# Attention's weighted sums written transposed, with the row sums and the gate factors on TensorE

## The chip, the cores and the metric

The kernel runs on one core of a Trainium2 chip. The metric is device microseconds of one execution, measured on the chip; the median of three runs stands for a kernel. One further execution is profiled, and all views of the profile below come from that one.

## What is computed

One decoder layer in float32 over 32 batches of 128 tokens with 128 features. The part that changes is the gated self-attention of the first block:

```python
qkv = einsum('bnf,fe->bne', x, w_qkv)            # 16 heads of 64
sim = 50 * tanh((q * 64**-0.5) @ k.T / 50)       # 128 x 128 per head
attn = softmax(where(causal, -max, sim))
out = attn @ v                                   # 128 x 64 per head
out = out * sigmoid(x @ w_gates)                 # one gate per token and head
x = layernorm(x + concat_heads(out) @ w_out)
```

After it come a cross-attention against 77 context rows (16 heads of 8, with a mask, biases and a layernorm) and a feed-forward part with eight experts, of which each token uses the one with the highest router probability, then a last layernorm.

## The kernel before, in words

The program is written by hand, engine by engine: each engine has its own list of instructions, and the engines wait for one another through semaphores, so the order on each engine is the order in the code. All five lists run through the same software pipeline, `run_steps`. In step n the self-attention of batch n runs, the cross-attention of batch m = n-1, the rest of the cross-attention and the second layernorm of batch r = n-2, and, ahead of time, the projections of q and k for a coming pair of batches and of v for batch n+1. In every fourth step (`r in GROUP_OF`) the router of four batches runs as well. The expert tiles follow after the last steps (`fill` and `REST`); they are not touched.

TensorE's order in a step n: `scores(0)`; the second half of the cross-attention's transposes for batch r (`transpose_probs(1, r)`, line 1244); `project_qk(0)` and `project_qk(1)` (line 1195); one transpose of `xrec8` (line 1259), which waits until VectorE has copied those transposes out (`xpT_b_kept`); `scores(2)` (line 1155); the cross-attention's weighted sums (line 1270); the transpose of `x1` (line 1276); `project_qk(2)`; the output product and three projections of the cross-attention (lines 1281 to 1289); `weigh(0)` (line 1225); the cross-attention's scores (line 1308); three matmuls of the projection of v (line 1210); `weigh(1)`; a transpose (line 1322); `project_qk(3)`; the gates (line 1332); two matmuls of the second half of v; eight transposes of `attn` (line 1339); [router]; the last matmul of v; `project_out` (line 1234); `transpose_probs(0, m)`.

`weigh(half)` takes a head's 128x128 probabilities as stationary operand and moves that head's v, 64 columns and a column of twos beside them, so that column 64 of the result is twice the row sum. Query rows lie on partitions. VectorE then takes the reciprocal of the sums (`over_sums`, line 773), multiplies with one plus the tanh of the gates (`with_gates`, line 779) and scales (`normalise`, line 784) into `attn`. TensorE transposes `attn`, ScalarE copies it out as `attnT` (line 671), and `project_out` multiplies with w_out.

VectorE's order in a step: copies of the cross-attention's transposes (line 821), `x1` (line 826), copies of q or k (`keep_qk`, line 765), copies and products for the cross-attention (lines 837 to 867), `over_sums(0)`, `with_gates(0)`, `normalise(0)`, line 878 (the second layernorm's output), `masked(0)` and `masked(1)` (line 791), `minimum(0)` (line 799), `shift(0)` (line 804), `masked(2)`, `masked(3)`, the three instructions of half 1, `minimum(1)`, `shift(1)`, the copy of x2T (line 904), `xsums` (line 811, each after ScalarE's exponential of line 657), the reciprocal of line 815, and the first layernorm's statistics (lines 946 to 950). ScalarE computes tanh and exp of the scores, copies v, half of q and k, and `attnT`; GpSimd masks causally (line 411).

Of the kernel before, what the change touches and what calls it, by code (L numbers as in the profile page):

```python
# [47 lines left out]
HEAD_W = DH + 1  # L48
# [93 lines left out]
def decoder_layer(nc, x, xT, ctxT, mask, w_qkv, w_gates, w_out, wq, bq, wk, bk, wv, bv, wo, bo,  # L142
# [4 lines left out]
    with ExitStack() as ctx:  # L147
# [12 lines left out]
        wg_sb = sb("wg_sb", [P, H])  # L160
        wout_sb = sb("wout_sb", [P, NCH, P])
# [25 lines left out]
        v1 = [sb(f"v1{u}", [P, H, HEAD_W]) for u in range(2)]  # L187
        probs = [sb(f"probs{g}", [P, 4, P]) for g in range(4)]
        gate_t = [sb(f"gate_t{u}", [P, H]) for u in range(2)]
        rsum = sb("rsum", [P, 2, 4])  # L190
        rgate = sb("rgate", [P, 2, 4])
        attn = sb("attn", [P, INNER])
# [84 lines left out]
        qk_kept, qk_b_kept = sem("qk_kept"), sem("qk_b_kept")  # L277
        scores_ready, tanh_done, exp_done, causal_done = (
            sem("scores_ready"), sem("tanh_done"), sem("exp_done"), sem("causal_done"))
        av_ready, attn_kept = sem("av_ready"), sem("attn_kept")  # L280
        attnT_ready, attnT_kept = sem("attnT_ready"), sem("attnT_kept")
# [36 lines left out]
        N_POOL_CONST = 21  # L318
# [90 lines left out]
        def _(pool):  # L409
# [26 lines left out]
            for u in range(2):  # L436
                const(pool.memset(v1[u][:, :, DH:HEAD_W], 2.0))
# [113 lines left out]
        def _(act):  # L551
# [50 lines left out]
            def step(q, v):  # L602
# [32 lines left out]
                def keep_v(half):  # L635

                    if has(n, -1, B - 2):
                        at_least(act, v_ready, 2 * (n + 1) + half + 1)
                        nc.scalar.copy(v1[1 - u][:, 8 * half:8 * half + 8, 0:DH],  # L639
                                       ps[:, 7, :].rearrange("p (h d) -> p h d", d=DH)).then_inc(v_kept, 1)  # L640

                def keep_qk(j):

                    if has(n, -2, B - 3):
                        at_least(act, qk_ready, 4 * (n + 2) + j + 1)
                        nc.scalar.copy((qT, kT)[u][1 - v // 2][:, 2 * j:2 * j + 2, :],
                                       ps[:, 6, :].rearrange("p (c t) -> p c t", c=2)).then_inc(qk_b_kept, 1)
# [4 lines left out]

# [10 lines left out]
                fill(n, "scores_a")  # L663
                keep_v(0)
                if has(n, 1, B):
                    exped_x(0)
                keep_qk(3)
                if has(n, 0, B - 1):
                    for k in range(2):
                        at_least(act, attnT_ready, 2 * n + k + 1)  # L670
                        nc.scalar.copy(attnT[:, 4 * k:4 * k + 4, :],  # L671
                                       ps[:, k, :].rearrange("p (c i) -> p c i", c=4)).then_inc(attnT_kept, 1)
                if has(n, -1, B - 2):
                    at_least(act, gates_ready, n + 2)
                    nc.scalar.activation(gate_t[1 - u][:], ps[:, 3, 0:H], ACT.Tanh, scale=0.5).then_inc(gates_kept, 1)
# [27 lines left out]
        def _(dve):  # L703
            S, X, R, G = Chain(dve, dve_s, 5), Chain(dve, dve_x, 4), Chain(dve, dve_r, 1), Chain(dve, dve_g, 11)
# [44 lines left out]
            def step(q, v):  # L749
# [10 lines left out]
                def keep_qk(j):  # L760

                    if has_qk:
                        at_least(dve, qk_ready, 4 * (n + 2) + j + 1)
                        dst = (qT, kT)[u][1 - v // 2]
                        dve.tensor_copy(dst[:, 2 * j:2 * j + 2, :],
# [653 lines left out]
```

## Time and profile before

| what | value |
|---|---|
| median of 3 runs | 793.87 us (793.79 to 794.97) |
| the profiled execution, its own time | 791.5 us |
| its span, first to last instruction | 789.8 us |
| mean granted TensorE clock | 0.963 of full speed |
| busy: TensorE / weight loads / VectorE / ScalarE / GpSimd | 90% / 80% / 71% / 48% / 33% |

Busy time is the time in which an engine executes; time waiting on a semaphore is not in it. Neighbouring instructions of one engine overlap by a little, so the pace of an engine is read from start to start, and the duration in a row is longer than that pace. A kernel's own median and its profiled execution differ by some 0.3% here.

### The profile page before, as it was taken

How to read it: one execution, taken by the hardware profiler on the slowest of the kernel's cores; microseconds unless marked ns; L12 is line 12 of the kernel's file. 1: busy time of each engine (PE TensorE's matmuls, PEld its weight loads, DVE VectorE, ACT ScalarE, POOL GpSimd, SP SyncE). 2: the span in 40 equal slices, each digit the busy share in tenths (PEclk: the TensorE clock that was granted, in tenths of full speed). 3: DMA queues.
4: the chain of work that ended last, by engine and by line, in shares of the span. 5: the costliest groups of instructions: out<-in, count | busy, mean ns of one | idle time of the engine just before them, and what ended most of it. 6: DMA issues, size and time to landing. Idle time of an engine off the chain costs nothing.

```text
span 789.8 us, 19337 instructions
## 1 busy us (share of the span) xinstructions
PE 709.6 (90%) x6815; PEld 634.0 (80%) x6815; DVE 560.6 (71%) x1626; ACT 379.7 (48%) x801; POOL 257.4 (33%) x455
## 2 busy tenths in 40 slices
PE   5999999999999999999999999999999888777993
PEld 4888888888888888888888888888888776777993
DVE  3377777777877777777777777778777756666663
ACT  4655554555455545554555355444554433454551
POOL 2222221323232322332332223232322321264775
PEclk9999999999999999999999899999999966899998
DMA  8100000000000000000000000000000003354660
GB/s 223 44 8 15 4 15 6 17 10 17 10 17 10 17 10 18 11 16 10 17 10 17 11 14 13 16 10 10 17 10 10 17 2 88 96 168 125 180 170 17
DMA packets 34196, 29.60 MB, mean 37 GB/s; under 512 B 9530, under 2 KB 27690, under 8 KB 34105
## 3 DMA queue, kind: packets, MB, share of 16 engines
q1 hardware_dynamic: 26216, 13.89, 6.8%
q10 hardware_dynamic: 5616, 10.23, 4.5%
q0 software_dynamic: 2272, 4.27, 1.6%
q8 instruction: 57, 0.93, 0.5%
q14 instruction: 35, 0.28, 0.1%
HBM read 22.95 MB, written 5.87 MB: 36 GB/s over the span
## 4 chain that ended last, share of the span: by engine, by line
PE 63%; DVE 26%; issue 5%; POOL 1%; ACT 1%; DMA 1%; POOLq 0%; DVEq 0%; ACTq 0%; SPq 0%
PE ps L1195 9%; PE ps L1155 9%; PE ps L1234 8%; PE ps L1225 8%; PE ps L1244 7%; DVE logits L791 6%; PE ps L1270 4%; DVE lowest L799 4%; DVE logits L804 4%; PE ps L1339 4%; DVE attn L784 4%; PE ps L1092 3%; PE ps L1106 3%; DVE rgate L779 1%; PE ps L1210 1%
## 5 line engine op out<-in xcount | busy, mean ns | idle before, releaser
L1225 PEld LDWEIGHTS ps<-v,probs 128*128 128x128 f32 x1024 | 124.4, 196 | 5.6 <-DVE attn L784 1.8
L1225 PE MATMUL ps<-v,probs 128*128 128x65 f32 x1024 | 124.9, 276 | 0.8 <-DVE attn L784 0.5
L411 POOL TENSOR_SCALAR_AFFINE_SELECT probs<-probs 128x512 f32<-128x512 f32 x128 | 81.3, 658 | 58.7 <-ACT probs L616 58.7
L610 ACT ACTIVATE probs<-ps 128x512 f32<-128x512 f32 x128 | 69.5, 595 | 64.0 <-PE ps L1155 64.0
L639 ACT COPY v<-ps 128x512 f32<-128x512 f32 x64 | 38.0, 593 | 119.0 <-PE ps L1210 118.9
L537 POOL COPY xrec<-xrec 128x128 f32<-128x128 f32 x32 | 9.2, 286 | 261.5 <-DVE xrec L815 261.5
L1195 PE MATMUL ps<-x_hi,w_hi 128*128 128x256 f32 x256 | 80.6, 315 | 8.9 <-DVE w_lo L1052 8.1
L657 ACT ACTIVATE logits<-logits 128x616 f32<-128x616 f32 x64 | 46.7, 730 | 63.8 <-DVE logits L804 63.8
L1155 PE MATMUL ps<-qT,kT 64*128 64x128 f32 x1024 | 75.3, 287 | 0.6 <-ACT b1T L565 0.6
L616 ACT ACTIVATE probs<-probs 128x512 f32<-128x512 f32 x128 | 73.8, 632 | 0.0
L1234 PEld LDWEIGHTS ps<-wout_sb,attnT 128*128 128x128 f32 x512 | 66.2, 207 | 8.0 <-ACT attnT L671 7.5
L1195 PE MATMUL ps<-x_hi,w_lo 128*128 128x256 f32 x256 | 72.6, 284 | 0.0
L1195 PE MATMUL ps<-x_lo,w_hi 128*128 128x256 f32 x256 | 72.5, 283 | 0.0
L1155 PEld LDWEIGHTS ps<-qT,kT 64*128 64x128 f32 x1024 | 62.9, 189 | 10.0 <-issue 8.0
L1234 PE MATMUL ps<-wout_sb,attnT 128*128 128x128 f32 x512 | 70.6, 295 | 0.1
L1244 PE MATMUL ps<-ident,logits 128*77 128x128 f32 x512 | 69.0, 279 | 0.0
L591 ACT ACTIVATE hidT<-ps,b1T 128x128 f32<-128x128 f32 x156 | 44.5, 367 | 46.1 <-PE ps L1092 46.1
L1339 PE MATMUL ps<-ident,attn 128*128 128x128 f32 x256 | 36.7, 289 | 31.9 <-DVE attn L784 31.9
L1339 PEld LDWEIGHTS ps<-ident,attn 128*128 128x128 f32 x256 | 28.8, 146 | 45.6 <-DVE attn L784 45.6
L811 DVE TENSOR_REDUCE xsum<-logits 128x8 f32<-128x616 f32 x64 | 50.5, 789 | 15.5 <-ACT logits L657 15.5
L1244 PEld LDWEIGHTS ps<-ident,logits 128*77 128x77 f32 x512 | 58.0, 149 | 3.6
L1195 PEld LDWEIGHTS ps<-x_hi,w_hi 128*128 128x128 f32 x256 | 51.0, 199 | 9.8 <-issue 8.1
(179 smaller groups left out, 1571.8 us busy)
## 6 DMA issues: line engine op xcount, KB each, us to landing
w<-in_W ACTq DMA_DIRECT2D x39, 256.0 KB
trow<-scratch SPq DMA_DIRECT2D x39, 66.0 KB, 2.2
xT_sb<-in_xT SPq DMA_DIRECT2D x16, 128.0 KB, 2.2
x_sb<-in_x SPq DMA_DIRECT2D x32, 64.0 KB, 1.9
w_sb<-in_W SPq DMA_DIRECT2D x4, 512.0 KB, 6.5
wqkv_sb<-in_w_qkv SPq DMA_DIRECT2D x3, 512.0 KB, 5.3
ctx_sb<-in_ctxT SPq DMA_DIRECT2D x32, 38.5 KB, 1.8
scratch<-nobody_row SPq DMA_DIRECT2D x8, 132.0 KB, 2.7
```

The source lines that it names most:

```text
L411: return pool.affine_select(out=out_ap, in_=in_ap, pattern=pattern, compare_op=op, fill=fill, base=base, channel_multiplier=cm)
L610: nc.scalar.activation(probs[g][:], ps[:, g % 2, :].rearrange("p (h i) -> p h i", h=4), ACT.Tanh, scale=1.0 / (DH ** 0.5 * SOFTCAP)).then_ ...
L616: nc.scalar.activation(probs[g][:], probs[g][:], ACT.Exp, scale=SOFTCAP).then_inc(exp_done, 1)
L657: nc.scalar.activation(logits[:, heads, :], logits[:, heads, :], ACT.Exp, scale=-1.0).then_inc(xexp_done, 1)
L791: dve.scalar_tensor_tensor(logits[:, 4 * g:4 * g + 4, :], ps[:, 2 + g, 0:4 * S2].rearrange("p (h k) -> p h k", h=4), -(XD ** -0.5), mask_s ...
L811: X.mark(dve.tensor_reduce(xsum[:, heads], logits[:, heads, :], AX.X, ALU.add))
L1155: last = mm(ps[:, w, k * P:(k + 1) * P], kT[v // 2][rows, h // 2, at], qT[v // 2][rows, h // 2, at], start=True, stop=True)
L1195: last = mm(ps[:, bank, c * 2 * P:(c + 1) * 2 * P], ws[a][:, e:e + P], xs[b][pair][:], start=(t == 0), stop=(t == 2))
L1225: last = mm(ps[:, w, k * HEAD_W:(k + 1) * HEAD_W], probs[g][:, k, :], v1[u][:, head_of(g, k), :], start=True, stop=True)
L1234: last = mm(ps[:, 6, 0:P], attnT[:, c, :], wout_sb[:, c, :], start=(c == 0), stop=(c == NCH - 1))
L1244: last = tr(ps[0:S2, 2 + g, k * P:(k + 1) * P], logits[:, 4 * g + k, :], ident[:])
L1339: last = tr(ps[:, w, c * P:(c + 1) * P], attn[:, (4 * w + c) * P:(4 * w + c + 1) * P], ident[:])
```

## The change

The stationary and the moving operand of `weigh` trade places: a head's v (128x64) is stationary, in one of two column tiles of TensorE, and its probabilities are moved, so the result is already transposed: features on partitions, queries along the free axis. The eight transposes of `attn` go. The row sums come from matmuls of their own, `sum_probs`, with a 128x32 stationary operand that is zero but for a column of twos; they leave all 16 heads' sums in one 128x128 region. VectorE takes one reciprocal and one product over that region. `spread_factors` brings the factors to the partitions of each head with matmuls of 32 rows, into four PSUM banks; ScalarE copies the weighted sums to SBUF meanwhile, and `normalise` multiplies the two. The four copies of q and k all go to ScalarE. The gates are computed transposed. In the step's order, `project_qk(3)` and `sum_probs` come before the cross-attention's scores, both halves of `weigh` and `spread_factors` behind them, `project_out` behind the first half of v. On VectorE all four `masked` come before `normalise`, `minimum` and `shift` behind it.

```diff
+            const(pool.memset(sum_cols[:], 0.0))
+            const(pool.memset(spread[:], 0.0))
...
+            for g in range(4):
+                const(pool.memset(sum_cols[:, g, g:(g + 1 if g < 3 else 32)], 2.0))
+            heads = spread[:].rearrange("p b (w d) -> p b w d", d=DH)
+            for k in range(4):
+                const(select(heads, heads, [[-2, 2], [-1, 2], [0, DH]], ALU.not_equal, base=-32 * k, cm=1, fill=1.0))
+                settle()
...
+                def keep_qk(j):
+
+                    if has(n, -2, B - 3):
+                        at_least(act, qk_ready, 4 * (n + 2) + j + 1)
+                        nc.scalar.copy((qT, kT)[u][1 - v // 2][:, 2 * j:2 * j + 2, :],
+                                       ps[:, 2 + j % 2, :].rearrange("p (c t) -> p c t", c=2)).then_inc(qk_kept, 1)
+
                 if has(n, 0, B - 1):
                     capped(0)
                     capped(1)
                     exped(0)
                     exped(1)
+                keep_qk(0)
+                keep_qk(1)
...
                 keep_qk(2)
-
+                keep_qk(3)
...
                 fill(n, "scores_a")
+                if has(n, 0, B - 1):
+                    at_least(act, y_kept, n)
+                    for half in range(2):
+                        at_least(act, av_ready, 2 * n + half + 1)
+                        nc.scalar.copy(attnT[:, 4 * half:4 * half + 4, :],
+                                       ps[:, half, :].rearrange("p (c i) -> p c i", c=4)).then_inc(av_kept, 1)
                 keep_v(0)
+                if has(n, -1, B - 2):
+                    at_least(act, gates_ready, n + 2)
+                    nc.scalar.activation(gate_t[1 - u][:], ps[:, 3, 0:P], ACT.Tanh, scale=0.5).then_inc(gates_kept, 1)
                 if has(n, 1, B):
                     exped_x(0)
...
+                def over_sums():
+
+                    at_least(dve, sums_ready, n + 1)
+                    S.mark(dve.reciprocal(rsum[:], ps[:, 6, 0:P]))
+
+                def with_gates():
                     dve.wait_ge(gates_kept, n + 1)
                     S.need()
-                    S.mark(dve.scalar_tensor_tensor(rgate[:], g, 1.0, rsum[:], ALU.add, ALU.mult))
+                    dve.scalar_tensor_tensor(rgate[:], gate_t[u][:], 1.0, rsum[:], ALU.add,
+                                             ALU.mult).then_inc(rgate_done, 1)
 
                 def normalise(half):
-                    dst = attn[:, 512 * half:512 * half + 512].rearrange("p (k g d) -> p g k d", g=2, d=DH)
-                    S.need()
-                    dve.tensor_tensor(dst, av_out[:, :, :, 0:DH],
-                                      rgate[:].unsqueeze(3).broadcast_to([P, 2, 4, DH]),
-                                      ALU.mult).then_inc(attn_kept, 1)
+                    at_least(dve, spread_ready, n + 1)
+                    at_least(dve, av_kept, 2 * n + half + 1)
+                    dve.tensor_tensor(attnT[:, 4 * half:4 * half + 4, :], ps[:, 2:6, half * P:(half + 1) * P],
+                                      attnT[:, 4 * half:4 * half + 4, :], ALU.mult).then_inc(attn_kept, 1)
...
                 if has_s:
-                    over_sums(0)
-                    with_gates(0)
-                    normalise(0)
-
+                    over_sums()
+                    with_gates()
+
+                if has_x:
+                    masked(0)
+                    masked(1)
...
                 if has_x:
-                    masked(0)
-                    masked(1)
+                    masked(2)
+                    masked(3)
+                fill(n, "scores_a")
+
+                if has_s:
+                    normalise(0)
+                    normalise(1)
+
+                if has_x:
                     minimum(0)
                     shift(0)
...
-                    elif j == 2:
-                        at_least(pe, y_kept, n)
-                        if n < 1:
-                            at_least(pe, qk_b_kept, 2 * (n + 2))
-                    elif j == 3:
-                        at_least(pe, qk_b_kept, 2 * (n + 2) + 1)
+                    else:
+                        at_least(pe, qk_kept, 4 * (n + 2) + j - 1)
...
+                def sum_probs():
+
+                    at_least(pe, y_kept, n)
+                    for g in range(4):
+                        at_least(pe, causal_done, 4 * n + g + 1)
+                        for k in range(4):
+                            last = mm(ps[32 * k:32 * k + 32, 6, 0:P], sum_cols[:, g, :], probs[g][:, k, :],
+                                      start=(g == 0), stop=(g == 3))
+                    last.then_inc(sums_ready, 1)
+
                 def weigh(half):
...
-                    for w in range(2):
-                        g = 2 * half + w
-                        at_least(pe, causal_done, 4 * n + g + 1)
-                        for k in range(4):
-                            last = mm(ps[:, w, k * HEAD_W:(k + 1) * HEAD_W], probs[g][:, k, :],
-                                      v1[u][:, head_of(g, k), :], start=True, stop=True)
+                    for k in range(4):
+                        for w in range(2):
+                            g = 2 * half + w
+                            h = head_of(g, k)
+                            last = mm(ps[DH * w:DH * w + DH, half, k * P:(k + 1) * P],
+                                      v1[u][:, DH * h:DH * h + DH], probs[g][:, k, :], start=True, stop=True)
                     last.then_inc(av_ready, 1)
 
+                def spread_factors(half):
+
+                    if half == 0:
+                        pe.wait_ge(rgate_done, n + 1)
+                        if has_x:
+                            at_least(pe, xscores_kept, 4 * m + 4)
+                        elif has_qk:
+                            at_least(pe, qk_kept, 4 * (n + 3))
+                    for k in range(4):
+                        rows = slice(32 * k, 32 * k + 32)
+                        last = mm(ps[:, 2 + k, half * P:(half + 1) * P], spread[rows, half, :], rgate[rows, :],
+                                  start=True, stop=True)
+                    if half:
+                        last.then_inc(spread_ready, 1)
+
                 def project_out(half):
-                    at_least(pe, attnT_kept, 2 * n + half + 1)
-                    if has_qk:
-                        at_least(pe, qk_b_kept, 2 * (n + 3))
+                    at_least(pe, attn_kept, 2 * n + half + 1)
...
                 fill(n, "y2")
+                project_qk(3)
                 if has_s:
-                    weigh(0)
+                    sum_probs()
...
+                if has_s:
+                    weigh(0)
+                    weigh(1)
+                    spread_factors(0)
+                    spread_factors(1)
                 fill(n, "scores_a")
                 fill(n, "scores_b")
                 for t in range(3):
                     project_v(0, t)
                 if has_s:
-                    weigh(1)
+                    project_out(0)
+                    project_out(1)
...
-                    mm(ps[:, 3, 0:H], xT_sb[next_x][:, half_x], wg_sb[:], start=True, stop=True).then_inc(gates_ready, 1)
-                project_v(1, 0)
-                project_v(1, 1)
-                if has_s:
-                    at_least(pe, attn_kept, 2 * n + 2)
-                    for w in range(2):
-                        for c in range(4):
-                            last = tr(ps[:, w, c * P:(c + 1) * P], attn[:, (4 * w + c) * P:(4 * w + c + 1) * P],
-                                      ident[:])
-                        last.then_inc(attnT_ready, 1)
+                    mm(ps[:, 3, 0:P], wg_rows[:], xT_sb[next_x][:, half_x], start=True, stop=True).then_inc(gates_ready, 1)
+                for t in range(3):
+                    project_v(1, t)
...
-                project_v(1, 2)
-                if has_s:
-                    project_out(0)
-                    project_out(1)
```

## Rows read from the trace of the kernel before

**Rows 1.** The page's first part: busy us, share of the span, instructions.

```profile
PE 709.6 (90%) x6815; PEld 634.0 (80%) x6815; DVE 560.6 (71%) x1626; ACT 379.7 (48%) x801; POOL 257.4 (33%) x455
```

**Rows 2.** Windows from one L1259 to the next: length, busy time by engine, PE clock.

```profile
335.70:355.10 19.40, 18.40 (x189) 16.25 (x188) 14.56 (x37) 9.95 (x20) 5.84 (x11) 1.00 0.06 17
355.10:376.40 21.30, 19.67 (x206) 17.51 (x204) 16.71 (x52) 10.21 (x21) 6.05 (x11) 1.00 0.04 10
434.70:459.10 24.40, 22.76 (x206) 20.67 (x204) 16.81 (x52) 10.34 (x21) 6.06 (x11) 0.86 0.03 8
```

**Rows 3.** Timeline of TensorE, 300 to 325 us: start, us, line, operation, count, idle before.

```profile
300.56 1.90 PE L1225 MATMUL ps<-v,probs 128*128 128x65 f32 x16
302.39 0.80 PE L1308 MATMUL ps<-k_exp,q1T 32*128 32x308 f32 x8
303.12 0.50 PE L1210 MATMUL ps<-w_hi,x_hi 128*128 128x512 f32 x1
...
303.92 1.89 PE L1225 MATMUL ps<-v,probs 128*128 128x65 f32 x16
...
308.33 1.09 PE L1339 MATMUL ps<-ident,attn 128*128 128x128 f32 x8 [0.99 <-DVE attn L784]
...
309.66 2.05 PE L1234 MATMUL ps<-wout_sb,attnT 128*128 128x128 f32 x16
...
314.46 0.36 PE L1195 MATMUL ps<-x_hi,w_hi 128*128 128x256 f32 x1
...
315.97 0.27 PE L1259 MATMUL ps<-ident,xrec 128*128 128x128 f32 x1
316.17 1.16 PE L1155 MATMUL ps<-qT,kT 64*128 64x128 f32 x16
317.26 1.08 PE L1270 MATMUL ps<-xprobsT,v_exp 77*32 77x128 f32 x32
318.27 0.33 PE L1276 MATMUL ps<-ident,x 128*128 128x128 f32 x1
...
319.99 1.90 PE L1225 MATMUL ps<-v,probs 128*128 128x65 f32 x16
```

**Rows 4.** Timeline of VectorE, 298 to 322 us, the same columns.

```profile
302.49 0.21 DVE L773 RECIPROCAL rsum<-ps 128x8 f32<-128x8 f32 x1 [0.21 <-PE ps L1225]
...
303.01 0.69 DVE L784 TENSOR_TENSOR attn<-ps,rgate 128x512 f32<-128x512 f32 x1
303.61 0.34 DVE L878 TENSOR_SCALAR kept_rows<-y,mv,rstd 128x128 f32<-128x128 f32 x1
303.87 0.85 DVE L791 SCALAR_TENSOR_TENSOR logits<-ps,mask_sb 128x308 f32<-128x308 f32 x2
304.76 0.80 DVE L799 TENSOR_REDUCE lowest<-logits 128x8 f32<-128x616 f32 x1
305.59 0.80 DVE L804 TENSOR_TENSOR logits<-logits,lowest 128x616 f32<-128x616 f32 x1
...
309.73 0.28 DVE L904 COPY x2T<-ps 128x128 f32<-128x128 f32 x1
...
311.30 0.80 DVE L811 TENSOR_REDUCE xsum<-logits 128x8 f32<-128x616 f32 x1 [0.59 <-ACT logits L657]
...
313.00 0.18 DVE L950 BATCH_NORM_AGGREGATE mv<-bn 128x2 f32<-128x6 f32 x1
314.31 1.28 DVE L821 COPY xprobsT<-ps 77x512 f32<-77x512 f32 x2 [1.12 <-PE ps L1244]
```

**Rows 5.** Groups by line and form: busy us, mean ns of one, idle before.

```profile
L657 ACT ACTIVATE logits<-logits 128x616 f32<-128x616 f32 x64 | 46.7, 730 | 63.8 <-DVE logits L804 63.8
L815 DVE RECIPROCAL xrec<-xsum 128x16 f32<-128x16 f32 x32 | 8.1, 253 | 1.1
L962 DVE RECIPROCAL kept_rows<-r_sum 128x4 f32<-128x4 f32 x7 | 1.2, 171 | 0.0
```

More of the change, by code:

```diff
@@ L160, in decoder_layer @@
         wg_sb = sb("wg_sb", [P, H])
+        wg_rows = sb("wg_rows", [P, P])
+        sum_cols = sb("sum_cols", [P, 4, 32])
+        spread = sb("spread", [P, 2, P])
         wout_sb = sb("wout_sb", [P, NCH, P])
@@ L186, in decoder_layer @@
         kT = [sb(f"kT{k}", [P, NCH, 2 * P]) for k in range(2)]
-        v1 = [sb(f"v1{u}", [P, H, HEAD_W]) for u in range(2)]
+        v1 = [sb(f"v1{u}", [P, INNER]) for u in range(2)]
         probs = [sb(f"probs{g}", [P, 4, P]) for g in range(4)]
[L189 to L192, printed above, removed]
+        gate_t = [sb(f"gate_t{u}", [P, P]) for u in range(2)]
+        rsum = sb("rsum", [P, P])
+        rgate = sb("rgate", [P, P])
         attnT = sb("attnT", [P, NCH, P])
@@ L317, in decoder_layer @@
         N_FIRST, N_OTHER, N_FFN = 2, 10, NFC
[L318 removed]
+        N_POOL_CONST = 30
         N_DVE_CONST = 5
@@ L638, in keep_v @@
                         at_least(act, v_ready, 2 * (n + 1) + half + 1)
[L639 to L647, printed above, removed]
+                        nc.scalar.copy(v1[1 - u][:, 512 * half:512 * half + 512], ps[:, 7, :]).then_inc(v_kept, 1)
                 if not has(n, 0, B - 1):
@@ L663, in step @@
                 fill(n, "scores_a")
+                if has(n, 0, B - 1):
+                    at_least(act, y_kept, n)
[3 more added lines that the diff above has]
+                                       ps[:, half, :].rearrange("p (c i) -> p c i", c=4)).then_inc(av_kept, 1)
                 keep_v(0)
+                if has(n, -1, B - 2):
+                    at_least(act, gates_ready, n + 2)
+                    nc.scalar.activation(gate_t[1 - u][:], ps[:, 3, 0:P], ACT.Tanh, scale=0.5).then_inc(gates_kept, 1)
                 if has(n, 1, B):
                     exped_x(0)
[L667 to L675, printed above, removed]
                 keep_v(1)
@@ L881, in step @@
                 if has_x:
-                    masked(0)
-                    masked(1)
+                    masked(2)
[5 more added lines that the diff above has]
+                if has_x:
                     minimum(0)
                     shift(0)
-                fill(n, "scores_a")
-                if has_x:
-                    masked(2)
-                    masked(3)
-                if has_s:
-                    over_sums(1)
-                    with_gates(1)
-                    normalise(1)
-                if has_x:
-                    minimum(1)
-                    shift(1)
                 fill(n, "scores_b")
@@ L904, in step @@
                     dve.tensor_copy(x2T[:, r % 4, :], ps[:, 2, 0:P]).then_inc(x2T_kept, 1)
+                if has_x:
+                    minimum(1)
+                    shift(1)
                 fill(n, "x2T")
@@ L1323, in step @@
                 fill(n, "x2T")
-                project_qk(3)
                 if has_v:
```

58 lines of the change are left out of this document (22 added, 36 removed).

## The prediction

> **What bounds the kernel now.** I read the page's busy shares first, then cut the span into windows from one transpose of `xrec8` to the next, which come once a step, and then laid one window's timelines of TensorE and VectorE side by side. TensorE is busy 90% of the span, VectorE 71% [rows 1]. The windows say how a step goes: 19.4 us at full clock, of which TensorE is busy 18.4 and VectorE only 14.6; a router step takes 21.3, and VectorE has 15 more instructions and 2.2 us more work in it [rows 2]. From 53.8 to 618.2 us there are 28 such windows, 21 plain ones (19.4 to 19.7 us but for one of 20.3) and 7 with a router. Three router windows are longer, 22.8, 22.8 and 24.4 us, and these are the ones in which the granted clock lies under 1 (0.93, 0.93, 0.86; the longest is shown).
>
> The timeline tells what a plain window is made of: TensorE goes from group to group with one hole of 0.99 us, before the eight transposes of `attn`, ended by `normalise` [rows 3]. So the step is TensorE's own work plus one wait for VectorE: weigh(0) to the next weigh(0) is 319.99 - 300.56 = 19.43 us.
>
> **What goes and what comes on TensorE.** Gone are two groups of `weigh` (1.90 and 1.89 us), the transposes (1.09) and the hole (0.99): 5.87 us with the ends of the rows [rows 3]. New are four things.
> - `sum_probs`: 32 instructions (a float32 matmul is two) in four 32-column tiles, the shape of line 1270, which takes 318.27 - 317.26 = 1.01 us for 32 [rows 3].
> - `weigh` in two 64-column tiles: 32 instructions. No row shows this shape. Bounds: 0.032 us each as in four tiles (1.0 us), or 0.128 each as in full-width `project_out` (16 in 2.05 us; 4.1 us). The nearest row is the scores, two tiles side by side in the other direction: 16 in 317.26 - 316.17 = 1.09 us, 0.068 each. I take 2.2 us.
> - `spread_factors`: 16 instructions in four 32-row tiles. Bounds 0.5 us (0.032 each) and 1.1 us (0.068). Line 1308 has these tiles with 308 columns moving: 8 in 0.73 us, so 0.091 each and by columns 0.038. I take 0.6.
> - The gates move 128 columns in place of 16, some 0.1 us.
>
> That is 3.9 for 5.9: TensorE alone would do a step in about 17.5 us. The forecast depends on whether anything lets it.
>
> One row speaks of tile shapes: the lone full-width transpose at 315.97 holds the engine 0.20 us until the scores in half-height tiles begin, against 0.114 for a matmul of the old `weigh` (16 in 302.39 - 300.56 = 1.83) [rows 3], so I add 0.1 us per change of shape on the path. The Trainium skill has a stricter rule (TensorEngine Tiling (Array Packing), Key Properties): a change of tiling mode drains TensorE. The trace shows no hole at such a change in [rows 3], only this slower pace.
>
> **VectorE, the new path.** Three of its four big blocks only change places. What is new in kind is the reciprocal: before, two of 128x8; now one of 128x128. Its price can be read. 16 columns take 253 ns and 4 columns 171 ns [rows 5], 6.8 ns a column, where a plain operation of VectorE takes about 1 ns a column (from its start to the next one's a `masked` of 308 columns takes 0.43 us, line 878 with 128 takes 0.26 [rows 4]). From the start of a reciprocal of 8 to `normalise` it is 303.01 - 302.49 = 0.52 us; 120 more columns add 0.82 us to the reciprocal and 0.13 to the product, 1.47 in all. Bounds of the reciprocal: steepest slope of the rows 7.8 ns (202 ns at 8 columns by [rows 4] against 171 at 4), so 1.13 us; from below, if only the plain 1 ns a column were paid, 0.33. I take 1.02 since two forms lie on that slope. The Trainium skill (VectorE: DVE Perf Modes, Walkthrough: the 8-slice pipeline in each mode) states that a reciprocal is an iterative divide with a repeat count of 8. At its 0.96 GHz that is an estimate of 8.3 ns a column and 1.2 us for this one, 0.18 more a step; the rows lie a little below it.
>
> Now follow VectorE from the moment the sums are in PSUM, start to start [rows 4], each row overlapping the next by about 0.08:
> - reciprocal and product 1.47, less 0.08 since `masked` need not wait for them: 1.39;
> - four `masked` and line 878 between them: two pairs of 0.89 and 0.26, and 0.01 to land: 2.05 (the score matmuls, 0.73, are done by then);
> - `spread_factors` may start only now, since it writes the banks that `masked` has read: 0.6 on TensorE, 0.1 for the tiles, 0.2 to land: 0.92 with the wait. `weigh` ends 0.73 + 2.2 = 2.9 us after `sum_probs`, the last `masked` 0.2 + 1.39 + 2.05 = 3.6, so TensorE stands still for 0.7;
> - `normalise` twice 0.60, `minimum` 0.83, `shift` 0.72: 2.75;
> - the copy of x2T, 0.20, for which TensorE first has to finish `project_out` (0.2 of waiting), `minimum` 0.83, `shift` 0.72: 1.95;
> - `xsums(0)` and the wait for the second exponential (0.73 [rows 5] behind `shift(1)`): 0.90 to the start of `xsums(1)`; 313.00 - 311.30 = 1.70 to the statistics' last instruction, 0.10 to the next, the two copies of line 821 1.28, 0.06 to release TensorE: 4.04.
>
> Sum 13.10 us. Then TensorE waits at `xrec8`'s transpose for exactly those copies, and from there to the sums it does 319.99 - 315.97 = 4.02 us (xrec8's transpose to the cross-attention's projections), `project_qk(3)` 0.79 (half of 315.97 - 314.46 and a first-matmul delay) and `sum_probs` 1.01, and 0.20 to land: 6.02. The loop is 19.12 us, 0.31 under the 19.43 of before. So VectorE's half of the loop takes what TensorE saved: it was covered by TensorE's work before, now TensorE stands at `spread_factors` (0.7 us), shortly before `transpose_probs(0)` (0.3, ScalarE's exponential behind the later `shift(0)`) and at `xrec8` (0.2). TensorE's own way from `spread_factors` round to that transpose is nearly as long: spread 0.7, v 0.80 (303.12 to 303.92), a wait of 0.17 for `normalise(0)`, `project_out` to `project_qk(1)` 315.97 - 309.66 = 6.31, transpose and gates 0.33, v 0.80, the 0.3: 9.4, against VectorE's 9.66.
>
> A router step puts its 2.2 us of VectorE work [rows 2] fully on this path, and 0.15 for landing: 21.4 to 21.5 us, against 21.3 before, where some of it lay beside TensorE's work.
>
> **What costs nothing.** The two copies of q and k that leave VectorE stood in front of its wait for TensorE's line 1270, so they give nothing. On ScalarE two copies more fall beside TensorE's matmuls: it is busy 10 of 19.4 us [rows 2]. Behind them stand tanh and exp of the second scores, which start when `scores(2)` ends, later than those copies; if that cover went, each 0.1 us there would delay `sum_probs`. `keep_qk(3)` is awaited by the score matmul of group 1, and `sum_probs` (1.01 us) lies between. GpSimd's nine more constants run while the weights are loaded and split. No DMA is added or moved past another.
>
> **The sum.** 21 plain windows at -0.31: -6.5 us; 7 router windows at +0.15: +1.0; prologue, the first two and last steps and the expert tiles at nothing, since they hold the same work. 791.5 - 5.5 = 786.0 on the profiled execution's scale; the median of the runs is 2.4 above that execution, so 788.4 us, 0.7% faster. Changes within 0.2% (1.6 us) can't be told from none here.
>
> **Rivals.**
> 1. *The saving arrives* (11%): the wide reciprocal costs little (0.33), and `weigh` overlaps it. Then the loop loses another 0.7 us, plain steps go to 18.4, and 28 windows at about -0.95 give 767 us. For it speaks only that TensorE was the bound; against it the two slopes of the reciprocal.
> 2. *`weigh` in column tiles does not run side by side* (8%): at 0.128 each it takes 4.1 us, ends 1.2 us after the last `masked`, and the loop is 20.3: 28 windows at +0.9 give 819 us. It adds from 2.9 us on and undoes the gain at 3.2. Against it: line 1270 runs four column tiles side by side.
> 3. *Each change of tile shape empties TensorE* (15%), as the skill's rule quoted above has it. In the loop there are three more (sums, spread, v behind it). By the length of a lone matmul's row, 0.27 us each [rows 3], that is 0.8 a step where I counted 0.1: the loop comes to about 19.8, 28 windows at +0.4 plus the routers' +1 give 806 us. For it: the slower pace at 315.97.
> 4. *The clock falls in more router steps* (14%). There TensorE will wait another 1.1 us in front of the router's placing matmuls, for the one-hot marks that VectorE makes behind the later `shift(1)`. A fall costs up to 3.1 us (24.4 against 21.3 [rows 2]); four more falls of 3.1 cancel the gain and end near 800 us.
> 5. *No measurable change* (12%): the reciprocal at its upper slope and the spread at 1.1 us take the 0.31 back: 794 us.
>
> **Chances.** Forecast 40%: its own range is 781 to 792 us. Faster by over 0.2%: the forecast and rival 1, 0.51. Within 0.2%: 0.13. Slower: 0.36, rivals 2, 3 and 4 almost whole. The range reaches from the forecast's lower end with some of a cheaper spread (777) to rival 3 (806); rivals 1 and 2 stay outside.
>
> **What would show it.** In the profile after: plain windows of about 19.1 us with VectorE busy over 80% of them; a reciprocal 128x128 of 1.0 us; `spread_factors` preceded by about 0.7 us of waiting for VectorE's `masked`, `xrec8`'s transpose by a short wait for line 821's copies; no hole of 1 us in front of transposes. Plain windows near 18.4 would show rival 1, a `weigh` over 2.9 us rival 2, groups that start late after a change of tiles rival 3, more router windows with a clock under 1 rival 4. What would make the prediction wrong altogether is a wait in VectorE's half of the loop that I have not seen, since every 0.1 us in it is worth 2.8 us.

## The result, and the profile after

The changed kernel takes 773.17 us (median of 4 runs, 770.63 to 777.84) against 793.83 (4 runs, 793.51 to 794.97). The ratio is 0.974, with a 95% interval of 0.970 to 0.979: 2.6% faster. The forecast was 788.4 us with a range of 777 to 806, so the sign is right, and the time lies under the range. The profiled execution is the slowest of the four: 777.84 us of its own, span 776.1, against 791.5 and 789.8 before.

The page's first part answers to [rows 1]:

```profile
PE 686.7 (88%) x8095; PEld 592.7 (76%) x8095; DVE 540.6 (70%) x1499; ACT 420.8 (54%) x865; POOL 263.7 (34%) x464
```

TensorE lost 23 us of work in spite of 1,280 more instructions, VectorE 20 us. The windows from one `xrec8` transpose (line 1275 now) to the next answer to [rows 2]: length, busy time of TensorE, its weight loads, VectorE, ScalarE and GpSimd, then the granted clock.

```profile
350.50:372.50 22.00, 20.20 (x246) 17.64 (x244) 16.61 (x49) 11.96 (x24) 6.21 (x12) 0.92 0.04 10
372.50:391.30 18.80, 17.59 (x229) 14.89 (x228) 13.72 (x32) 10.88 (x22) 5.81 (x11) 1.00 0.07 18
629.70:650.00 20.30, 15.19 (x180) 12.01 (x180) 13.77 (x33) 5.68 (x10) 6.81 (x12) 0.84 0.14 36
```

A plain window takes 18.8 us (20 of them have a mean of 18.83, before 19.46) where 19.12 was predicted. VectorE is busy 13.72 of 18.80 us in it, 73%, where over 80% was forecast. All 7 router windows lie at 21.5 to 22.2 with a clock of 0.92, where before 3 of 7 were under 1. The third row is the last step, 20.3 us with a clock of 0.84. Before it took 23.6 us, with a clock of 0.58:

```profile
640.70:664.30 23.60, 21.51 (x139) 18.56 (x139) 13.80 (x35) 5.69 (x10) 6.83 (x12) 0.58 0.08 21
```

Cut at the same transposes, with the windows read to 0.1 us, the 13.7 us of span are found so:

| stretch | before | after | change | predicted |
|---|---|---|---|---|
| start to the first `xrec8` transpose | 53.8 | 57.0 | +3.2 | 0 |
| 21 plain windows | 409.5 | 396.7 | -12.8 | -6.5 |
| 7 router windows | 154.9 | 153.8 | -1.1 | +1.0 |
| the last two steps | 46.1 | 42.5 | -3.6 | 0 |
| rest, the expert tiles | 125.5 | 126.1 | +0.6 | 0 |

TensorE's timeline of one plain step, start, length, line, shapes and the wait before, answers to [rows 3]:

```profile
298.81 1.08 PE L1215 MATMUL ps<-probs,sum_cols 128*32 128x128 f32 x32
299.82 0.80 PE L1325 MATMUL ps<-k_exp,q1T 32*128 32x308 f32 x8
300.55 1.97 PE L1228 MATMUL ps<-probs,v 128*64 128x128 f32 x32
303.26 0.73 PE L1242 MATMUL ps<-rgate,spread 32*128 32x128 f32 x16 [0.74 <-DVE logits L791]
303.91 0.50 PE L1205 MATMUL ps<-w_hi,x_hi 128*128 128x512 f32 x1
...
308.35 1.07 PE L1260 MATMUL ps<-ident,logits 128*77 128x128 f32 x8 [0.48 <-ACT logits L668]
...
312.80 0.27 PE L1275 MATMUL ps<-ident,xrec 128*128 128x128 f32 x1
313.00 1.16 PE L1154 MATMUL ps<-qT,kT 64*128 64x128 f32 x16
...
317.63 1.08 PE L1215 MATMUL ps<-probs,sum_cols 128*32 128x128 f32 x32
```

The reader is to see two holes, 0.74 us before `spread_factors` and 0.48 before `transpose_probs(0)`, no hole before the transposes of `attn`, which are gone, and none at `xrec8`'s transpose (312.80), where 0.2 us was forecast. `weigh` in two 64-column tiles takes 1.97 us for 32 instructions, both groups together, where the two groups of before took 1.90 and 1.89. No wait stands where the tile shape changes: behind the two groups in 32-row tiles, the next group starts 0.73 us (line 1325) and 0.65 us (line 1242) after their own start. VectorE's side of the same step answers to [rows 4]:

```profile
299.95 0.96 DVE L774 RECIPROCAL rsum<-ps 128x128 f32<-128x128 f32 x1 [0.24 <-PE ps L1215]
301.02 0.30 DVE L779 SCALAR_TENSOR_TENSOR rgate<-gate_t,rsum 128x128 f32<-128x128 f32 x1
301.23 0.86 DVE L791 SCALAR_TENSOR_TENSOR logits<-ps,mask_sb 128x308 f32<-128x308 f32 x2
...
304.04 1.29 DVE L785 TENSOR_TENSOR attnT<-ps,attnT 128x512 f32<-128x512 f32 x2 [0.93 <-PE ps L1242]
...
306.99 0.29 DVE L897 COPY x2T<-ps 128x128 f32<-128x128 f32 x1
...
311.40 1.25 DVE L821 COPY xprobsT<-ps 77x512 f32<-77x512 f32 x2
```

From the sums to the last of these copies the view shows VectorE only one wait, the 0.93 us while the factors are spread. The first 23 us of TensorE show where the prologue lost its time:

```profile
10.43 0.41 PE L1190 MATMUL ps<-x_hi,w_lo 128*128 128x256 f32 x1
12.10 0.58 PE L1190 MATMUL ps<-x_hi,w_hi 128*128 128x256 f32 x1 [1.26 <-ACT qT L637]
...
22.78 1.16 PE L1154 MATMUL ps<-qT,kT 64*128 64x128 f32 x16
```

The third group of projections, at 12.10, waits for ScalarE's first copy of q, and that waits for GpSimd's constants:

```profile
11.47 1.07 ACT L637 COPY qT<-ps 128x512 f32<-128x512 f32 x2 [1.35 <-POOL head_rows L413]
```

These end at 11.4 us (6.3 before). In the kernel before the first copy of q, then VectorE's, began no earlier:

```profile
11.58 1.28 DVE L765 COPY qT<-ps 128x512 f32<-128x512 f32 x2
```

But there the third group had a PSUM bank of its own and did not need that copy. TensorE ran 18 matmuls before its first wait, where it now runs 12, and it was at full clock by then:

```profile
12.86 0.39 PE L1195 MATMUL ps<-x_hi,w_hi 128*128 128x256 f32 x1 [0.74 <-ACT qT L646]
```

So the later constants and the missing bank make the early wait of 1.26 us together. On GpSimd four selects for `spread` are new in front of them, and the one for `ident` takes 1.15 us:

```profile
5.74 2.91 POOL L413 TENSOR_SCALAR_AFFINE_SELECT spread<-spread 128x256 f32<-128x256 f32 x4
8.71 1.15 POOL L413 TENSOR_SCALAR_AFFINE_SELECT ident<-ident 128x128 f32<-128x128 f32 x1
```

### The profile page after: what moved, and what is told of

Same layout as the page of the kernel before. It is cut to its first block, busy times and chain, and to the rows that moved or that the text cites. A ratio compares the mean times of both kernels' runs of the same rounds, so it can differ in the third digit from the quotient of the medians.

```text
span 776.1 us, 21882 instructions
## 1 busy us (share of the span) xinstructions
PE 686.7 (88%) x8095; PEld 592.7 (76%) x8095; DVE 540.6 (70%) x1499; ACT 420.8 (54%) x865; POOL 263.7 (34%) x464
## 4 chain that ended last, share of the span: by engine, by line
PE 65%; DVE 20%; issue 6%; ACT 4%; POOL 3%; DMA 1%; POOLq 0%; ACTq 0%; DVEq 0%
PE ps L1190 12%; PE ps L1154 10%; PE ps L1250 8%; PE ps L1260 7%; DVE logits L791 6%; PE ps L1286 4%; PE ps L1215 4%; PE ps L1205 4%; DVE rsum L774 4%; PE ps L1242 3%; PE ps L1091 3%; PE ps L1105 2%; ACT logits L668 2%; POOL out L479 1%; DVE logits L804 1%
## 5 line engine op out<-in xcount | busy, mean ns | idle before, releaser
L1260 PE MATMUL ps<-ident,logits 128*77 128x128 f32 x512 | 75.5, 295 | 12.7 <-ACT logits L668 11.6
L679 ACT COPY attnT<-ps 128x512 f32<-128x512 f32 x64 | 37.5, 586 | 82.3 <-PE ps L1228 80.0
L1260 PEld LDWEIGHTS ps<-ident,logits 128*77 128x77 f32 x512 | 61.2, 159 | 26.8 <-ACT gate_t L684 20.2
L1154 PE MATMUL ps<-qT,kT 64*128 64x128 f32 x1024 | 80.8, 302 | 0.9 <-ACT b1T L574 0.9
L1154 PEld LDWEIGHTS ps<-qT,kT 64*128 64x128 f32 x1024 | 67.8, 202 | 10.6 <-issue 8.7
L1250 PEld LDWEIGHTS ps<-wout_sb,attnT 128*128 128x128 f32 x512 | 59.6, 191 | 11.7 <-DVE attnT L785 11.7
L1250 PE MATMUL ps<-wout_sb,attnT 128*128 128x128 f32 x512 | 65.7, 281 | 0.8 <-DVE attnT L785 0.8
L1228 PEld LDWEIGHTS ps<-probs,v 128*64 128x64 f32 x1024 | 55.2, 137 | 13.2 <-issue 13.2
L1228 PE MATMUL ps<-probs,v 128*64 128x128 f32 x1024 | 63.0, 276 | 0.0
L785 DVE TENSOR_TENSOR attnT<-ps,attnT 128x512 f32<-128x512 f32 x64 | 41.2, 686 | 30.0 <-PE ps L1242 30.0
L791 DVE SCALAR_TENSOR_TENSOR logits<-ps,mask_sb 128x308 f32<-128x308 f32 x128 | 54.9, 472 | 0.0
```

The lines of the kernel that those rows point to most:

```text
L785: dve.tensor_tensor(attnT[:, 4 * half:4 * half + 4, :], ps[:, 2:6, half * P:(half + 1) * P], attnT[:, 4 * half:4 * half + 4, :], ALU.mult) ...
L791: dve.scalar_tensor_tensor(logits[:, 4 * g:4 * g + 4, :], ps[:, 2 + g, 0:4 * S2].rearrange("p (h k) -> p h k", h=4), -(XD ** -0.5), mask_s ...
L1154: last = mm(ps[:, w, k * P:(k + 1) * P], kT[v // 2][rows, h // 2, at], qT[v // 2][rows, h // 2, at], start=True, stop=True)
L1228: last = mm(ps[DH * w:DH * w + DH, half, k * P:(k + 1) * P], v1[u][:, DH * h:DH * h + DH], probs[g][:, k, :], start=True, stop=True)
L1250: last = mm(ps[:, 6, P:2 * P], attnT[:, c, :], wout_sb[:, c, :], start=(c == 0), stop=(c == NCH - 1))
L1260: last = tr(ps[0:S2, 2 + g, k * P:(k + 1) * P], logits[:, 4 * g + k, :], ident[:])
```

## The experiments

Theory: the step is set by two loops of nearly equal length. Both go from the sums on TensorE through VectorE's reciprocal, product and `masked` to `spread_factors`. From there one goes on through VectorE to line 821's copies and on to `xrec8` (18.73 us), the other through TensorE's own work and its 0.48 us hole to the same transpose (18.82 us). The rivals are that one of the two alone sets the step. All edits are made to the changed kernel; ratios are to the kernel before.

**Two edits that each close one thing, and both together.** `exp_first` puts ScalarE's first exponential of the cross-attention in front of the gates' tanh; `min_early` puts VectorE's subtraction of the minima in front of `normalise`.

```diff
-                if has(n, -1, B - 2):
...
-                    nc.scalar.activation(gate_t[1 - u][:], ps[:, 3, 0:P], ACT.Tanh, scale=0.5).then_inc(gates_kept, 1)
                 if has(n, 1, B):
                     exped_x(0)
+                if has(n, -1, B - 2):
...
+                    nc.scalar.activation(gate_t[1 - u][:], ps[:, 3, 0:P], ACT.Tanh, scale=0.5).then_inc(gates_kept, 1)
```

```diff
+                if has_x:
+                    minimum(0)
                 if has_s:
                     normalise(0)
                     normalise(1)
                 if has_x:
-                    minimum(0)
                     shift(0)
```

> On ScalarE the first exponential of the cross-attention goes in front of the gates' tanh. Theory: the plain window is the longer of two loops that both start at the sums and pass through the wide reciprocal and the four masked up to spread_factors; from there one goes round on TensorE (18.82 us a step, with a hole of 0.48 us in front of transpose_probs(0)), the other through VectorE to the copies of line 821 (18.73 by its rows). The hole goes, TensorE's loop falls to 18.34, VectorE's stays: plain windows of about 18.73, a new hole of some 0.4 us in front of xrec8's transpose, total about 3 us less. Rival, TensorE's chain with its holes is the only bound: plain windows of 18.35, about 12 us less.

> On VectorE minimum(0) goes in front of normalise(0), into the 0.93 us in which VectorE waits for spread_factors. Theory of two loops: VectorE's loop falls by 0.8 to 17.9, TensorE's keeps its 18.82, because the exponential that opens transpose_probs(0) still stands behind the gates' tanh on ScalarE: plain windows unchanged at 18.8, total within 2 us. Rival, VectorE's chain alone is the bound: plain windows near 18.0, over 20 us less.

> Both moves together. Theory of two loops: TensorE's loop 18.34, VectorE's 17.9, plain windows about 18.35, total 12 to 14 us less, more than the sum of the two single moves. Rival, either chain alone is the bound: the sum of what the single moves gave.

Measured: 771.42, 773.28 and 770.37 us, ratios 0.974 [0.968, 0.981], 0.977 [0.973, 0.981] and 0.972 [0.967, 0.977]. The totals can't be told from the changed kernel's 773.17 (770.63 to 777.84), so the windows have to speak: plain ones take 18.77, 18.82 and 18.77 against 18.83. The first closes the 0.48 us hole, and another opens where TensorE meets VectorE's loop:

```profile
307.19 0.33 PE L1275 MATMUL ps<-ident,xrec 128*128 128x128 f32 x1 [0.21 <-DVE xprobsT L821]
```

So closing TensorE's hole alone is worth 0.06 us (0.1 was expected): VectorE's loop takes over. With `min_early` alone the hole stays at 0.47 and nothing moves: there TensorE's loop holds the step. Neither loop alone sets it, so both rivals fall. Both edits together were to give 18.35, and this missed. VectorE's timeline with both edits shows why:

```profile
302.44 0.79 DVE L804 TENSOR_TENSOR logits<-logits,lowest 128x616 f32<-128x616 f32 x1
...
304.18 0.29 DVE L898 COPY x2T<-ps 128x128 f32<-128x128 f32 x1 [0.95 <-PE ps L1346]
```

The copy of x2T waits 0.95 us for a transpose that TensorE has only behind `project_out`. VectorE came earlier and stood still there: a third loop, within 0.1 us of the other two.

**That wait taken away:** to the two edits a third is added, the copy of x2T goes behind the later `minimum` and `shift`.

```diff
-                if has_r:
...
-                    dve.tensor_copy(x2T[:, r % 4, :], ps[:, 2, 0:P]).then_inc(x2T_kept, 1)
                 if has_x:
                     minimum(1)
                     shift(1)
+                if has_r:
...
+                    dve.tensor_copy(x2T[:, r % 4, :], ps[:, 2, 0:P]).then_inc(x2T_kept, 1)
```

> The two moves of e3_both and a third: VectorE's copy of x2T goes behind shift(1). In e3_both VectorE waited 0.95 us for line 1346's transpose, which TensorE issues only after project_out. Theory: that wait was a third loop, spread_factors, v and project_out on TensorE, then VectorE's minimum(1) and all behind it; with the copy behind shift(1) it is gone, TensorE's loop of about 18.35 is the longest: plain windows 18.3 to 18.45, 10 us less than the changed kernel. Rival, something else on VectorE holds the step: 18.7 again.

Measured: 758.80 us, ratio 0.959 [0.953, 0.965]. The windows of that kernel:

```profile
245.80:264.20 18.40, 17.65 (x230) 14.97 (x229) 13.82 (x33) 11.20 (x22) 5.92 (x11) 1.00 0.07 19
```

Plain windows 18.37, as expected. The third loop is confirmed. Part of the total's gain is the clock's: 2 of the 7 router windows show a fall here, 5 with the two edits alone.

**The price of the wide reciprocal:** a plain copy stands in its place, which leaves the division by the sums out.

```diff
-                    S.mark(dve.reciprocal(rsum[:], ps[:, 6, 0:P]))
+                    S.mark(dve.tensor_copy(rsum[:], ps[:, 6, 0:P]))
```

> The 128x128 reciprocal is left out: a copy of the same region stands in its place, so the factors are not 1/sum. Theory (the reciprocal's width stands in both loops): the instruction falls from 0.96 to about 0.28 us, the hole in front of spread_factors from 0.74 to under 0.1, plain windows to 18.15, total 18 to 20 us less. Rival (TensorE's work is the bound and the hole only moves elsewhere): plain windows over 18.6, total within 5 us.

Measured: 753.76 us, ratio 0.950 [0.946, 0.955]; plain windows 18.24. The hole before `spread_factors` shrinks from 0.74 to 0.16 us:

```profile
293.12 0.73 PE L1242 MATMUL ps<-rgate,spread 32*128 32x128 f32 x16 [0.16 <-DVE logits L791]
```

The copy takes 0.29 us in place of 0.96, and of these 0.67 us the step gains 0.59 (0.68 was expected). So the reciprocal over 128 columns costs 0.6 us a step more than a copy would: that is what rival 1 would have had.

**Line 878 out of the way:** the normalised rows of the cross-attention are written behind the last `masked`, so they fall into VectorE's own wait for `spread_factors`.

```diff
-                if has_r:
...
-                    dve.tensor_scalar(kept_rows[:, r % ROWS, 0:P], y2[:], mv[:, 1, 0:1], rstd[:, 1:2], ALU.subtract,
...
                 if has_x:
                     masked(2)
                     masked(3)
+                if has_r:
...
+                    dve.tensor_scalar(kept_rows[:, r % ROWS, 0:P], y2[:], mv[:, 1, 0:1], rstd[:, 1:2], ALU.subtract,
...
```

> On VectorE line 878 (0.25 us, start to start) goes behind the last masked, into its wait for spread_factors. Theory: every loop of a step passes from the sums through the reciprocal, the product and the four masked to spread_factors, so what is taken out of this stretch shortens the step in full: hole in front of spread_factors 0.74 to about 0.5, plain windows 18.82 to 18.57, about 7 us less in total. Rival, the stretch has slack: plain windows unchanged.

Measured: 764.11 us, ratio 0.965 [0.959, 0.970]; plain windows 18.60, and the hole is 0.49 us:

```profile
299.21 0.73 PE L1242 MATMUL ps<-rgate,spread 32*128 32x128 f32 x16 [0.49 <-DVE logits L791]
```

The step follows the edit's 0.25 us almost fully (0.23), which is what a loop without slack does. The rest of this kernel's gain comes from its router windows, 20.4 to 20.6 us with a clock of 1.00 in all seven.

**The prologue:** ScalarE's wait for all of GpSimd's constants is taken out; those of VectorE, TensorE and the DMA queue stay.

```diff
-            act.wait_ge(pool_const, N_POOL_CONST)
             run_steps(act, step, early=keep_b1)
```

> ScalarE's wait for GpSimd's constants, before its first step, is taken out (nothing that ScalarE runs reads or writes them; the engines that do keep theirs). Theory: the later end of the constants (11.4 us against 6.3 before) holds back the first copies of q by 1.35 us, TensorE stands still for over 1 us at its start and stays at half clock till about 19.6 us in place of 11.7: without the wait the first scores start near 19 in place of 22.8, the first xrec8 transpose comes at 53 to 54.4 us. Rival, the four copies of q and k on ScalarE alone make the start late: first scores after 21.5 us still.

Measured: 773.08 us, ratio 0.975 [0.969, 0.981]. ScalarE's copy starts at 10.18 us with no wait, and the scores on TensorE follow earlier:

```profile
10.82 0.58 PE L1189 MATMUL ps<-x_hi,w_hi 128*128 128x256 f32 x1 [0.28 <-ACT qT L637]
...
19.14 1.16 PE L1153 MATMUL ps<-qT,kT 64*128 64x128 f32 x16
```

The place is right: 19.14 us against 22.78, and the first `xrec8` transpose at 53.4 against 57.0. But not all of that is the wait. In the eight profiled executions with it, the changed kernel's own among them, ScalarE's copy starts at 11.4 to 12.0 us; in the three without, at 9.9 to 10.2. That is some 1.7 us. The first scores start at 20.1 to 24.2 with the wait and at 19.0 to 20.0 without, since TensorE goes on at half speed (0.21 us from one of these matmuls to the next) for a stretch that differs between executions. With the wait, the first `xrec8` transpose comes at 54.4 us in the two where full clock came by 11.0 (`exp_first`, `min_early`), at 57.0 in the changed kernel, where it came at 19.4, and at 58.4 in the one where it came at 22.0. Without the wait it comes at 52.9 and 53.4 in the two where full clock came at 11.5. So at an equally early full clock the wait is worth 1.0 to 1.5 us; whether it also delays the clock these runs do not settle, since full clock came by 11.0 with it, too. The total stays where it was: 6 of this execution's 7 router windows were at 0.92, and its interval is too wide to show a gain of 2 us.

**The router's one-hot marks first,** before the sums of the cross-attention, to shorten TensorE's wait there.

```diff
-                if has_x:
-                    xsums(0)
                 if r in GROUP_OF:
                     G.need()
...
                     dve.tensor_tensor(one_hot[:, 0:size, :], key, for_experts(r_first),
                                       ALU.is_equal).then_inc(one_hot_done, 1)
+                if has_x:
+                    xsums(0)
```

> In router steps xsums(0) goes behind the one-hot marks on VectorE. Theory: TensorE's hole of 1.05 us in front of the placing matmuls falls to about 0.4, and the granted clock stays at 1 in all or nearly all router windows: 20.8 us each (VectorE's work there is the same), against 22.0 in those in which it falls. Rival, the hole in front of placing has nothing to do with the clock: falls in some router windows as before, at about the same number as in the other kernels of this family (2 to 7 of 7).

Measured: 773.52 us, ratio 0.975 [0.971, 0.979]. The wait before the placing matmuls falls from 1.05 to 0.47 us, and all seven router windows have the full clock:

```profile
423.60:444.40 20.80, 18.80 (x245) 16.09 (x243) 16.32 (x49) 12.14 (x25) 6.11 (x11) 1.00 0.04 10
```

This looked like the cause of the clock's falls, but the kernel with line 878 late has the old wait and no fall either:

```profile
362.37 0.19 PE L1376 MATMUL ps<-one_hot_b,before_b 128*128 128x32 bf16 x1 [1.04 <-DVE one_hot L923]
```

And the kernel before has no wait there at all, and falls in three windows. So the experiment is inconclusive on the cause, and the total gained nothing. In the profiled execution the router windows gave 7.8 us, and the last two steps took 4.4 of them back, 46.9 us at clocks of 0.77 and 0.74:

```profile
599.20:624.50 25.30, 19.79 (x203) 15.26 (x203) 17.26 (x53) 9.02 (x17) 6.80 (x12) 0.77 0.06 14
```

**All six edits, and all but the one-hot marks.**

> All moves that took time out, together: first exponential in front of the gates, minimum(0) and line 878 in the wait for spread_factors, the copy of x2T behind shift(1), the one-hot marks in front of xsums(0), no wait for the constants on ScalarE. Theory (loops through spread_factors): TensorE's loop 18.35 less 0.25: plain windows 18.1; router windows about 20.2 where the clock holds; first scores near 19 us; total about 750 us. Rival: with several holes closed another chain of the step takes over, plain windows 18.35 as in e9_x2T_late and the total at 757.

> As e10_all, but with xsums(0) in front of the one-hot marks as in the changed kernel. If the hole in front of the placing matmuls makes the clock fall, some router windows of this kernel show a granted clock of 0.92 and take 1.2 us more, none of e10_all does, and it is 2 to 9 us slower. If the falls hang on something else, both kernels show as many.

Measured: 752.11 us (6 runs, 750.06 to 752.84), ratio 0.948 [0.945, 0.951]; without the move of the marks 752.73, ratio 0.949 [0.945, 0.953]. Plain windows 18.12 and 18.13, and router windows 20.6 to 21.0 with a clock of 1.00 in all seven of both, where 20.2 was expected.

```profile
91.40:109.50 18.10, 17.61 (x229) 14.93 (x228) 13.47 (x32) 11.18 (x22) 4.71 (x10) 1.00 0.06 15
```

Only the hole before `spread_factors` is left in a plain step:

```profile
289.83 0.73 PE L1242 MATMUL ps<-rgate,spread 32*128 32x128 f32 x16 [0.48 <-DVE logits L790]
```

The version with all edits beats both kernels, by 5.2% and, by the two ratios, by 2.7%. The marks' place makes no difference to the total.

## Why the prediction was right and wrong

**Right: the shared stretch through VectorE, and two of the three holes.** `spread_factors` was to wait 0.7 us and waits 0.74; `transpose_probs(0)` 0.3, and it waits 0.48 for ScalarE's exponential; the wait before the `attn` transposes is gone. VectorE's wide reciprocal takes back part of what TensorE saved: the row was sized at 1.02 us and is 0.956. The experiments show that every loop runs through VectorE up to `spread_factors`: what is taken off there arrives (the reciprocal 0.59 of 0.67, line 878 0.23 of 0.25). The estimate worked out from the repeat count that the Trainium skill states (VectorE: DVE Perf Modes, Walkthrough: the 8-slice pipeline in each mode) was 1.2 us, further off than the rows.

**Wrong: which branch closes the loop.** From the start of `spread_factors` round to `xrec8`'s transpose the forecast gave TensorE 9.4 us and VectorE 9.66, with TensorE waiting 0.2 at the end. By the timelines TensorE takes 9.54 (303.26 to 312.80) and VectorE 9.45 (0.78 + 4.69 + 3.98 in the table below), and no wait stands there. So TensorE's branch, with its hole of 0.48 us, is the longer by 0.1 us. The sign of VectorE being busy over 80% failed, too: 73%.

**Wrong: the term "21 plain windows at -0.31".** It measured -0.61 (12.8 us over 21). It is the difference of two loops of 19 us, and most terms of the new one were a little long. By the timelines, start to start, predicted and measured:

| term | predicted | measured |
|---|---|---|
| sums to the reciprocal's start | 0.20 | 0.13 |
| reciprocal and product | 1.39 | 1.28 |
| `masked` and line 878 | 2.05 | 2.03 |
| spread, to `normalise` | 0.92 | 0.78 |
| `normalise` to the later `minimum` and `shift` | 4.70 | 4.69 |
| from there to the release of TensorE | 4.04 | 3.98 |
| `xrec8` to the end of the sums | 5.82 | 5.84 |
| loop | 19.12 | 18.73 |

None is off by more than 0.14 us, together they are 0.39, and the windows came 0.1 above that loop, at TensorE's own 18.82. The forecast's whole gain was 0.31. So the term was mis-sized by as much as it was worth: 6.3 us over the 21 windows.

**Wrong: "GpSimd's nine more constants run while the weights are loaded and split".** They do, but ScalarE waits for all of them before its first copy of q, and TensorE now needs that copy one group earlier. The prologue cost 3.2 us in the profiled execution. Where full clock came early, kernels with the same wait lose only 0.6 us (54.4 against 53.8); the other 2.6 go with the half clock until 19.4 us, a stretch that differs between executions.

**Wrong the other way:** the router windows were to cost 21.4 to 21.5. Where the clock holds, a kernel with the same router work takes 20.8 (`exp_first`, the marks moved); here the clock fell in all seven, so they gave 1.1 us in place of costing 1.0. The last two steps, put at nothing, gave 3.6, nearly all of it in the last one, where the clock is 0.84 in place of 0.58. In this family of kernels the last two steps take 41.5 to 46.9 us, and no run shows that the change made this difference: as far as is known it was luck.

**Wrong: the scale.** 2.4 us were added for the median over the profiled execution. Here the median lies 4.7 under it. The four runs' mean clocks are 0.959 (the profiled one) and 0.965, 0.965, 0.972, so fewer falls in the other three are likely, but only argued: they have no trace. The miss of 15.2 us is thus 8.2 in the five stretches (6.3 + 2.1 + 3.6 - 3.2 - 0.6) and 7.1 in the scale, rounded. Only the 6.3 and a part of the 2.1 are a matter of the loop.

**The rivals.** Rival 2 falls: `weigh` runs side by side, 0.06 us an instruction. Rival 3 falls: no wait stands at a change of tiles, and the Trainium skill's rule that a change of mode drains TensorE (TensorEngine Tiling (Array Packing), Key Properties) cost nothing that these rows show: a lone transpose holds the engine 0.20 us (312.80 to 313.00), as before the change. Rival 4 happened in part: seven falls in place of three. A fall here costs 1.2 us (22.0 against 20.8), not 3.1, which came from a window with a clock of 0.86, so it cancelled little. The wait before the placing matmuls was forecast at 1.1 us and is 1.05. Rival 1's time of 767 us was not reached, though 773 lies nearer to it than to the forecast; the reciprocal keeps plain windows at 18.8 in place of 18.4. Rival 5's own sum was off: 0.11 us for the reciprocal and 0.5 for the spread are 0.6, twice the 0.31 that they were to cancel.

**Open** is what makes the clock fall in router steps. In the profiled executions 0 to 7 of the 7 windows have it: 7 in the changed kernel, 3 in the kernel before, 6 without the wait for constants, none with line 878 late, with the marks moved or in the two versions with most edits. It does not go with the wait before the placing matmuls: that wait is 1.04 us with line 878 late, without a fall, and absent in the kernel before, with three. Open, too, is how much of the prologue's loss the missing third bank would give back; no run tries it.

## What to carry to other kernels

Where two engines alternate in a loop, a forecast made as the difference of two loops is only as good as the sum of its terms: at 19 us and seven terms, errors of up to 0.14 us each are the whole answer, so give such a term a range of its own. When a loop without slack is found, look at what the engine does in it that could fall into one of its own waits (`minimum(0)` and line 878 here), and at what else stands in front of a wait: six moves together were worth as much again as the change itself (773 to 752 us, after 794 to 773), a part of it from router steps in which the clock held. Single moves may show nothing where three loops lie within 0.1 us of each other, and new constants are to be followed to whoever waits for the last of them. A stretch that differs in the granted clock between the two profiles is to be set apart before a change gets the credit for it.

## What was not expected of the hardware

GpSimd's select over 128x128 took 0.29 us in the kernel before, where VectorE's first split of the weights (`w_lo`) starts only at 6.76 us:

```profile
5.12 0.29 POOL L411 TENSOR_SCALAR_AFFINE_SELECT ident<-ident 128x128 f32<-128x128 f32 x1
```

It takes 1.15 us in the changed one, beside such a split, and ends just behind it:

```profile
8.41 1.31 DVE L1048 TENSOR_TENSOR w_lo<-wqkv_sb,w_hi 128x1024 fp32r<-128x1024 f32 x1 [0.61 <-ACT w_hi L570]
```

`w_lo` ends at 9.72, the select for `ident` at 9.86 (8.71 and 1.15 us). In the version with all edits the two end at 9.74 and 9.89; in the one with `min_early` alone, where that select ran between two of VectorE's splits, it took 0.29. The Trainium skill (SBUF — State Buffer, Who interferes with whom) has these two engines share one pair of ports under an exclusive lock; these ends agree with that.

The reciprocal's 0.956 us over 128 columns against 171 ns over 4 [rows 5] is 6.3 ns a column, less than the 6.8 of the rows and the 8.3 estimated beside them.
